# TensorE's places for layer 0's chunks moved one to three banks back (further before the last group of a block), and GpSimd's gathers split 4, 3, 3 in place of 5, 5

**Profile.** The page is one execution under the profiler, slowest core; times in us unless marked ns, Lnnn a source line. Parts: engine busy times, 40 slices in busy tenths (PEclk is TensorE's granted clock), DMA queues, the critical chain, the costliest instruction groups (busy, mean ns, idle before and its releaser), DMA issues.

```text
span 657.8 us, 11968 instructions
## 1 busy us (share of the span) xinstructions
PE 624.4 (95%) x2825; PEld 492.5 (75%) x2825; DVE 531.7 (81%) x1198; ACT 500.1 (76%) x1601; POOL 493.1 (75%) x464
## 2 busy tenths in 40 slices
PE   0789989999999899999999999999999999999998
PEld 0357767777788687887879787887879787787757
DVE  1687979899893898989894898989894898989950
ACT  3167878789783798989884898988884898988951
POOL 6768888898989888898986888898987889450000
PEclk9999999999999999999999999999999999999999
DMA  7456422130404031130304013130404013000000
GB/s 238 133 133 231 125 60 75 12 122 7 129 6 129 7 80 55 25 109 10 124 5 130 5 37 96 12 122 5 130 4 123 10 30 105 0 1 0 1 0 1
DMA packets 51623, 43.20 MB, mean 66 GB/s; under 512 B 36953, under 2 KB 40588, under 8 KB 51437
## 3 DMA queue, kind: packets, MB, share of 16 engines
q1 hardware_dynamic: 46081, 40.22, 20.8%
q0 software_dynamic: 5120, 1.29, 2.3%
q10 hardware_dynamic: 364, 1.12, 0.5%
HBM read 40.67 MB, written 1.94 MB: 65 GB/s over the span
## 4 chain that ended last, share of the span: by engine, by line
PE 73%; POOL 13%; issue 4%; DVE 0%; POOLq 0%; ACT 0%; DVEq 0%
PE bank L567 18%; PE bank L569 17%; PE bank L568 17%; PE g_ps L590 5%; PE g_ps L580 4%; POOL emb L408 4%; POOL pairs L264 4%; POOL pair_low L448 3%; PE x_ps L528 2%; PE x_ps L529 2%; PE x_ps L530 2%; PE x_ps L521 2%; POOL pair_high L446 1%; POOL spread L425 1%; PE turn_ps L506 1%
## 5 line engine op out<-in xcount | busy, mean ns | idle before, releaser
L720 ACT ACTIVATE terms<-bank,x_tokens 128x128 f32<-128x128 f32 x1472 | 459.0, 509 | 104.9 <-PE bank L569 95.1
L567 PE MATMUL bank<-w_high,x_high 128*128 128x512 f32 (+1 forms) x640 | 274.4, 429 | 3.1 <-DVE chain L894 2.0
L569 PE MATMUL bank<-w_high,x_low 128*128 128x512 f32 (+1 forms) x640 | 248.9, 389 | 0.0
L568 PE MATMUL bank<-w_low,x_high 128*128 128x512 f32 (+1 forms) x640 | 248.4, 388 | 0.0
L894 DVE SCALAR_TENSOR_TENSOR chain<-bank,x_tokens,chain 128x128 f32<-128x128 f32 x768 | 218.3, 341 | 29.7 <-PE bank L569 28.9
L873 DVE TENSOR_REDUCE x<-terms 128x64 f32<-128x1600 f32 x128 | 231.3, 1807 | 0.4
L408 POOL DMA_INDIRECT emb<-in_tables,ids_block x130 | 124.1, 954 | 36.1 <-issue 32.5
L567 PEld LDWEIGHTS bank<-w_high,x_high 128*128 128x128 f32 x640 | 120.3, 188 | 37.4 <-issue 6.0
L568 PEld LDWEIGHTS bank<-w_low,x_high 128*128 128x128 f32 x640 | 120.5, 188 | 30.4 <-issue 4.1
L569 PEld LDWEIGHTS bank<-w_high,x_low 128*128 128x128 f32 x640 | 119.9, 187 | 25.9
L264 POOL TENSOR_TENSOR pairs<-pairs,firsts 117x512 f32<-117x512 f32 x90 | 116.6, 1296 | 5.2 <-DMA fields_twice<-x_scratch 4.3
(11 more groups left out here) (61 smaller groups left out, 343.6 us busy)
## 6 DMA issues: line engine op xcount, KB each, us to landing
pairs<-x_scratch SPq DMA_DIRECT2D x46, 468.0 KB
firsts<-x_scratch SPq DMA_DIRECT2D x16, 234.0 KB
w<-in_w SPq DMA_DIRECT2D x4, 624.0 KB, 6.1
fields_twice<-x_scratch SPq DMA_DIRECT2D x32, 78.0 KB
w<-in_w SPq DMA_DIRECT2D x1, 2496.0 KB, 9.7
pairs<-x_scratch SPq DMA_DIRECT2D x30, 78.0 KB
emb<-in_tables,ids_block POOLq DMA_INDIRECT x130, 2.3
x_scratch<-emb SPq DMA_DIRECT2D x32, 40.0 KB, 2.0
```

Source lines behind the costliest of these rows:

```text
L567: nc.tensor.matmul(ps, high, w1_high[:, ws], start=True, stop=False)
L568: nc.tensor.matmul(ps, high, w1_low[:, ws], start=False, stop=False)
L569: nc.tensor.matmul(ps, low, w1_high[:, ws], start=False, stop=True).then_inc(s_y, 1)
L720: ins = nc.scalar.activation(terms[t % 2][:, :, ACT_FIELDS.index(i)], bank[k % RING][:, S * r:S * (r + 1)], ACT.Copy, scale=x0_tokens[t // ...
```

**Old kernel.**

| what | before |
|---|---|
| time, median of 3 runs | 663.55 us (663.4 to 663.74) |
| the profiled execution's time | 659.65 us |
| its span | 657.8 us |
| PE busy | 624.4 us (95%) |
| POOL (GpSimd) busy | 493.1 us (75%) |
| DVE (VectorE) busy | 531.7 us (81%) |
| ACT (ScalarE) busy | 500.1 us (76%) |
| PE busy from 70 to 175 us | 99.7 of 105 us |
| PE busy from 220 to 600 us | 380.0 of 380 us |
| three products of a full bank, or of a chunk | 0.70 us (starts 0.23 us apart) |

**Reference program.**

```python
e = jnp.stack([tbl_0[ids[:, 0]], ..., tbl_38[ids[:, 38]]], axis=1)   # 512 x 39 x 16
x0 = xk = e
for idx, s in enumerate([128, 128, 128]):
    w = weights[idx].reshape(39, fk, s)
    out = jnp.einsum('bid,bjd,ijs->bsd', x0, xk, w) + biases[idx][None, :, None]
    outs.append(out)
    xk = out
z = jnp.sum(jnp.concatenate(outs[1:], axis=1), axis=-1)
h = jnp.maximum(jnp.concatenate([z, dense_ctx], axis=1) @ W_top1 + b_top1, 0.0)
h = jnp.maximum(h @ W_top2 + b_top2, 0.0)
y = h @ W_top3
```

**Patch.** Chunks 1 to 4 get later places for most groups. For the group behind the first of a block nothing but the places of chunks 0 to 4 moves; the group behind the last of a block now takes the same list as that one (the condition on `g`), which puts its chunk 0 from (0, 4) to (1, 5). Behind GpSimd's chunk 0 come four gathers, behind chunk 1 three and behind chunk 2 three.

```diff
-LAYER0_AT = ((0, 4), (1, 3), (1, 8), (2, 3), (2, 6), (3, 1), (3, 3))
-
-SECOND_GROUP_AT = ((1, 3), (1, 6), (1, 8), (2, 3), (2, 6), (3, 1), (3, 3))
+LAYER0_AT = ((0, 4), (1, 3), (2, 0), (2, 4), (2, 7), (3, 1), (3, 3))
+
+SECOND_GROUP_AT = ((1, 5), (1, 7), (1, 9), (2, 4), (2, 7), (3, 1), (3, 3))
...
-                        gathers({0: range(5), 1: range(5, GATHERS)}.get(c, ()))
+                        gathers({0: range(4), 1: range(4, 7), 2: range(7, GATHERS)}.get(c, ()))
...
-                        at = (SECOND_GROUP_AT if g == 0 else LAYER0_AT)[c]
+                        at = (SECOND_GROUP_AT if g % GROUPS == 0 else LAYER0_AT)[c]
```

**Outcome.** The kernel now needs 0.57% more time.

The kernel after the change takes 666.87 us (median of 12 runs, 665.33 to 668.85) against 663.64 us for the kernel before in the same comparison (12 runs, 661.59 to 665.09): the ratio is 1.0057, 95% interval 1.0042 to 1.0072. It is slower by 3.2 us at the medians. The two traces lie further apart, 663.5 against 657.8 us of span, and that difference is taken apart here. It is larger than the measured one because the traced execution of the kernel before (659.65 us) is faster than all twelve of its runs, while that of the kernel after (665.33 us) is the fastest of its twelve. Single executions of one kernel scatter: 33 further runs of the kernel before lie between 658.63 and 665.82 us.

The account below looks back on a forecast made before the run. The prediction took TensorE to bound the kernel from 220 to 600 us and GpSimd to pace the first block. Minus 1.3, plus 0.7 and three times 0 to 0.2 us were taken as minus 0.8: 662.7 us, range 661.3 to 664.0.

Parts of the forecast that it names:

- The gain in the first block: First block, paced by GpSimd: waits for low parts move from chunk 2 to chunks 3 and 4; TensorE about 1.3 us ahead.
- What is given back at the first return: First return of the loop: chunk 4, placed behind bank 7, no longer fills TensorE's wait for VectorE there; costs 0.7 us.
- TensorE bounds the kernel from 220 to 600 us, where it is busy without a gap; no chunk's place can save anything there: From 220 to 600 us: TensorE never idles, so moving chunks saves nothing; the change can act only in the first block.
- The later loads: Later blocks: slot freed 12 us later, loads 3.4 us; GpSimd may fall behind TensorE, giving 665.5 us; slower by over 0.2%: 0.09.
- The tile that lost its chunk: First tile of a block's last group: without its chunk, VectorE may hold TensorE 0 to 0.2 us, three times.

**Why the prediction was wrong.**

The prediction was 662.7 us, 0.8 us faster than before. The measured outcome is a kernel slower by 3.2 us (666.87 against 663.64 us, ratio 1.0057), and its main cause is the return of the loop: the three first blocks are three turns of one loop body, and where the engines jump back to its start, VectorE and ScalarE have no instructions for a while. The change made that stop longer, because the gathers that GpSimd issues last in the body end later, and the loads behind them then share the DMA queues with the instructions. It also moved the chunk that had filled TensorE's wait behind the stop. Two measurements show it. With the loop written out, the same change costs nothing (657.84 us with it, 657.92 us without it). With only these last gathers put back to 5 and 5, VectorE's stop at the second return fell from 5.68 to 2.74 us, and the kernel stood at 1.0018 of the kernel before (0.9997 to 1.0039) instead of 1.0057 (1.0042 to 1.0072). How the cost splits between the gathers and the places is less certain: with the new places alone and all gathers at 5 and 5 the kernel still stood at 1.0043 (1.0019 to 1.0067), and with the later last gathers alone, in the old places, also at 1.0043 (1.0019 to 1.0068).

The Trainium skill, in "Runtime: NRT & Kernel Launch", section "Instruction fetch mechanics", says that a taken branch to a target outside the engine's two-page window forces a DMA fetch of the target page before execution goes on, as prefetch runs only in sequence. The traces agree: one to three packets of instructions start in each stop, and VectorE's stop is 2.5 to 6.1 us with the jump and 1.35 us without it. That the loop's start lies outside the window is not shown by itself, and the profile does not say to which engine a packet goes.

- **The gain in the first block was right.** GpSimd prepares the chunks of layer 0 in order and paces the first block. The prediction put the gain at 1.3 us, because ten gathers still stand ahead of chunks 3 and 4 and the waits only move there. Counted from GpSimd's first product in the loop, the first block gained 1.19 us in the trace, and chunks 3 and 4 waited 0.53 and 0.34 us where chunk 2 had waited 1.16. With the new places alone, and five and five gathers, the same stretch was as short (113.35 against 113.44 us): the spreading of the gathers adds nothing.
- **What is given back at the first return was right in size.** It was priced at 0.70 us, because a chunk (chunk 4) that had filled TensorE's wait for bank 7 there now stands behind that bank. The wait grew from 0.41 to 1.08 us, and 0.83 us were lost in all, in two traces in which VectorE stopped about equally long (4.95 and 5.06 us). Where it stopped for 6.12 us, in the kernel with only the last gathers put back, TensorE lost 4.39 us there against 2.50 before.
- **The step that failed is "TensorE bounds the kernel from 220 to 600 us, where it is busy without a gap; no chunk's place can save anything there".** It is true that nothing can be saved there, but the prediction gave the second return no term for a loss either. There VectorE had stopped for 2.51 us in the kernel before, and the filled banks in the ring had just covered it: TensorE lost 0.06 us. A hidden stop does not show among TensorE's waits. In the trace after it grew to 5.68 us and cost TensorE 3.94 us, more than all other terms together; with the new places alone and the stop still short it cost 1.07 us.
- **The later loads were named, but with the wrong victim.** The prediction's way to the slower side had the later gathers and loads, and a slot freed later, hold up GpSimd in the later blocks, and through it TensorE. GpSimd's waits for a slot did grow, from 18.0 to 25.3 us over the whole span, but TensorE waited for no low part after 174 us. The engines that were held up had nothing to do with these operands, and met them only as traffic beside their instructions.
- **The tile that lost its chunk was mis-sized.** It was taken as 0 to 0.2 us, three times, and came out at 0.35 us each, 1.05 us. Without a chunk the tile took 7.68 us where ten banks need about 7.3 (8.03 us with one chunk, less 0.70). The kernel before shows the same: its last four tiles hold no chunk and take 7.61 to 7.63 us each, and in three of them VectorE is busy from end to end. So VectorE's pace is the likely limit; that was not tested by itself.
- **The sum did not follow from its terms.** Minus 1.3, plus 0.7 and plus 0 to 0.6 make minus 0.6 to 0.0, not the minus 0.8 that was taken. With the sizes that the traces show (minus 1.19, plus 0.83, plus 1.05), the same terms make plus 0.7 us, which gives 664.2 us, just above the stated range of 661.3 to 664.0 us. The second return, with 3.88 us more than before in the traces, is the largest part of the miss.

What stays open is how long the instructions are held up under traffic. VectorE worked again 2.05 to 2.61 us behind the first packet of instructions in all ten stops, so a stop is longer when that packet comes later. At the second return the packet came later as the loads came nearer (0.62 us behind the body's end before, 3.60 us after), but at the first return it came 2.49 to 3.85 us behind it in no order of the loads' start, and one trace of each kernel gives no mean.

**What to carry to other kernels.**

Before moving anything near the end of a loop's body, look at what each engine does in the first microseconds of the next turn: a stop put down to "issue", or one longer than at the same place elsewhere, is time that a ring of buffers is covering, and it is slack already spent. Bulk loads that may start at several points should lie away from the return of a loop, and work that needs no buffer from the stopped engines is worth most right behind it. Where the body fits, writing the loop out can be worth more than any placing: here 0.5 to 0.8% of the time.

**What the runs showed of the hardware.**

The jump back of this loop came with a stop of VectorE of 2.5 to 2.8 us where no more than 0.25 MB of loads moved in the stop, and of 3.6 to 6.1 us where 0.44 to 1.39 MB did; one to three packets of instructions of 8 KB started in a stop, the first of them 0.6 to 3.9 us behind the body's last product, and VectorE worked again 2.05 to 2.61 us behind that. Without the jump VectorE waited 1.35 us with the same loads at up to 78% of the queues. Writing the loop out, which takes the two returns away, was worth 4.0 us of 661.90 us to the kernel before, though its trace showed only 2.0 us of waits of TensorE there. Part of that gap is the traced execution, which at 659.65 us was faster than its kernel's median.
